# A two-layer graph network: a copy ahead of the sigmoids on ScalarE, a product one place earlier on VectorE, and three scans moved to the opening

### What is the reference?

```python
m1_s, m1_v = _cg_tp(msg_s, msg_v, y0, y1, ...)       # msg = table[src] + table[dst]
a = m1_s @ W_alpha; a = where(a > 0, a, 0.2 * a); a = sum(a * alpha_dot)
amax = segment_max(a, dst); ex = exp(a - amax[dst])
val_s = m1_s @ Ws_val
val_v = einsum(m1_v, Wv_val) * sigmoid(val_s @ Wg)   # the gate
val_s = sigmoid(val_s)
m2_s, m2_v = _cg_tp(val_s, val_v, y0, y1, ...)
hs, hv = m2_s @ Ws_vlin, einsum(m2_v, Wv_vlin)       # stored, then weighted by ex and summed over dst
```

### What does the change do?

On ScalarE, in each stage, the copy of the turned head block (`t2` to `MT2`) comes ahead of the two sigmoids. On VectorE, in each stage, `crossed0` comes ahead of `scaled`, so that `scaled` is directly followed by `mixed_dots`. Two scans, a memset and a reduce that depend on the destinations alone are taken from behind the stages to the opening.

```diff
--- before.py
+++ after.py
@@ -1165,8 +1165,8 @@
 
             def stage0(t, total):
                 weigh0(t + 1, total, 1)
+                copies(t + -2, total, "t2", TR2, MT2, "c2", "h")
                 squash(t + -1, total)
-                copies(t + -2, total, "t2", TR2, MT2, "c2", "h")
                 copies(t, total, "t1", TR1, MT, "c1", "e1")
                 weigh2(t + -1, total)
                 weigh0(t + 2, total, 0)
@@ -1465,6 +1465,18 @@
             dve.sem_inc(s_flag, 1)
 
             dve.sem_inc(s_tab0, 1)
+            def back(ap):
+                n = ap.shape[-1]
+                last = ap[:, n - 1:n]
+                return bass.AP(last.tensor, last.offset, [list(ap.ap[0]), [-ap.ap[-1][0], n]])
+
+            scan = nc.vector.tensor_tensor_scan
+
+            dve.wait_ge(s_p["tr"], 5)
+            nc.vector.memset(last_seg[:, NC - 1:NC], 0.0)
+            ch.count(scan(first_seg, brk[:, 0:NC], brk[:, 0:NC], 0.0, ALU.min, ALU.min))
+            ch.count(scan(back(last_seg[:, 0:NC - 1]), back(brk[:, 1:NC]), back(brk[:, 1:NC]), 0.0, ALU.min, ALU.min))
+            ch.count(nc.vector.tensor_reduce(ends[:, 1, 0:1], brk[:, 1:NC], AX.X, ALU.min))
             dve.wait_ge(s_y, 16)
             dve.wait_ge(s_tab0d, 160)
 
@@ -1625,8 +1637,8 @@
                 ups = gated_up(t + -1, total)
                 parts = products0(t + 1, total, joined)
                 done = summed(t + -1, total, ups)
+                crossed0(t + 1, total, parts)
                 scaled(t + -1, total, done)
-                crossed0(t + 1, total, parts)
                 dots = mixed_dots(t + -1, total)
                 bent_sums(t + -1, total)
                 mixed_rest(t + -1, total, dots)
@@ -1637,20 +1649,10 @@
                 rest_of_v0(t + 1, total, parts, crosses)
             loop_steps(dve, Q, NS, False, 1, 2, stage0)
             ch.restart()
-
-
-            def back(ap):
-                n = ap.shape[-1]
-                last = ap[:, n - 1:n]
-                return bass.AP(last.tensor, last.offset, [list(ap.ap[0]), [-ap.ap[-1][0], n]])
-
-            scan = nc.vector.tensor_tensor_scan
             general = dve.value_load(flag[0:1, 0:1], min_val=0, max_val=EP)
             with dve.If(general == 0):
                 for h in range(H):
                     ins = ch.count(scan(gmax[:, h, :], brk[:, 0:NC], alog[:, :, h], NEG, ALU.add, ALU.max))
-                    if h == 0:
-                        ch.count(nc.vector.tensor_reduce(ends[:, 1, 0:1], brk[:, 1:NC], AX.X, ALU.min))
                 ch.wait()
                 for h in range(H):
                     ch.count(scan(back(gmax[:, h, :]), back(brk[:, 1:NC + 1]), back(gmax[:, h, :]), NEG, ALU.add, ALU.max))
@@ -1663,9 +1665,6 @@
                 dve.sem_inc(s_ends, 1)
                 places_all = dstf[:, :].rearrange("p (s k) -> p s k", s=NS1)
                 ch.count(TT(places_all, places_all, ax(nbase[:, :], (1, NS1), (0, 2 * Q1)), ALU.add))
-                nc.vector.memset(last_seg[:, NC - 1:NC], 0.0)
-                ch.count(scan(first_seg, brk[:, 0:NC], brk[:, 0:NC], 0.0, ALU.min, ALU.min))
-                ch.count(scan(back(last_seg[:, 0:NC - 1]), back(brk[:, 1:NC]), back(brk[:, 1:NC]), 0.0, ALU.min, ALU.min))
                 dve.wait_ge(s_erow, 1)
                 er = edge_rows
                 ch.step(nc.vector.tensor_copy(er[:, :, :].rearrange("h i p -> h (i p)"), E1[0:H, 0, :]))
```

### What did one profiled run look like?

The page is one execution under the profiler, slowest core; times in us unless marked ns, Lnnn a source line. Parts: engine busy times, 40 slices in busy tenths (PEclk is TensorE's granted clock), DMA queues, the critical chain, the costliest instruction groups (busy, mean ns, idle before and its releaser), DMA issues. The chain is left out here.

```text
span 3863.4 us, 96593 instructions
## 1 busy us (share of the span) xinstructions
PE 3508.7 (91%) x21340; PEld 2636.8 (68%) x21340; DVE 3558.7 (92%) x12738; ACT 3055.4 (79%) x11217; POOL 2490.6 (64%) x2474
## 2 busy tenths in 40 slices
PE   4999999999999999999999975996999999999997
PEld 3888888888888888888888865885333333333335
DVE  5999999999999999999999997885999999999995
ACT  4888888888888888888888864774787777887774
POOL 1777777776777777776776720110777777777772
PEclk8999999999999999999999997997999999999999
DMA  4333333333333333333333338992334334444334
GB/s 110 92 95 92 94 92 95 90 90 90 91 90 90 92 91 90 90 91 89 91 91 91 90 91 265 273 273 79 92 96 95 95 94 95 95 96 96 93 95 115
DMA packets 296922, 411.02 MB, mean 106 GB/s; under 512 B 98580, under 2 KB 231572, under 8 KB 296596
## 3 DMA queue, kind: packets, MB, share of 16 engines
q0 software_dynamic: 127568, 211.04, 24.7%
q1 hardware_dynamic: 169284, 199.21, 16.1%
HBM read 309.09 MB, written 100.94 MB: 106 GB/s over the span
## 5 line engine op out<-in xcount | busy, mean ns | idle before, releaser
L654 POOL DMA_INDIRECT ACC<-src_tab,idx x784 | 775.2, 989 | 414.1 <-issue 202.0
L654 POOL DMA_INDIRECT TAB<-dst_tab,idx x784 | 807.4, 1030 | 256.0 <-issue 236.8
L721 POOL DMA_INDIRECT ACC<-hid_tab,idx x784 | 807.3, 1030 | 243.9 <-issue 243.0
L800 PE MATMUL TR<-ident,M 128*128 128x128 f32 x4704 | 664.3, 277 | 97.9 <-DVE M L1532 89.4
L800 PEld LDWEIGHTS TR<-ident,M 128*128 128x128 f32 x4704 | 520.6, 141 | 191.2 <-DVE M L1532 189.2
L1126 ACT ACTIVATE MT<-TR 128x768 f32<-128x768 f32 x784 | 610.6, 861 | 3.5 <-PE TR L800 3.5
L1115 ACT ACTIVATE ACC<-W,ACC 128x64 f32<-128x64 f32 x2352 | 597.0, 360 | 0.0
L849 PE MATMUL HP<-w_hv,MT 128*128 128x128 f32 x3136 | 520.0, 288 | 0.0
L824 PE MATMUL E<-w_mv,MT 128*128 128x128 f32 x3136 | 477.0, 275 | 0.0
L824 PEld LDWEIGHTS E<-w_mv,MT 128*128 128x128 f32 x3136 | 436.9, 191 | 0.0
L1309 ACT ACTIVATE ACC<-TR,y 128x128 f32<-128x128 f32 (+1 forms) x1568 | 418.8, 552 | 7.1 <-PE TR L984 7.0
(11 more groups left out here) (279 smaller groups left out, 7837.8 us busy)
## 6 DMA issues: line engine op xcount, KB each, us to landing
h_tab<-ACC SPq DMA_DIRECT2D x392, 160.0 KB
SC<-h_tab SPq DMA_DIRECT2D x50, 640.0 KB, 5.0
TAB<-h_tab SPq DMA_DIRECT2D x48, 640.0 KB, 5.2
ACC<-in_e64T SPq DMA_DIRECT2D x98, 256.0 KB
ACC<-src_tab,idx POOLq DMA_INDIRECT x784
TAB<-dst_tab,idx POOLq DMA_INDIRECT x784
ACC<-hid_tab,idx POOLq DMA_INDIRECT x784, 3.7
agg_tab<-ACC POOLq DMA_DIRECT2D x49, 240.0 KB, 4.1
```

The costliest lines, as they stand in the source:

```text
L654: pool.indirect_dma_start(tile[:, v.slot8, g, :], None, table.ap(), bass.IndirectOffsetOnAxis(ap=idx[:, v.sslot, c:c + 1], axis=0))\
L721: pool.indirect_dma_start(gat1[:, v.slot8, g, :], None, hid_tab.ap(), bass.IndirectOffsetOnAxis(ap=idx[:, v.sslot, c:c + 1], axis=0))\
L800: ins = nc.tensor.transpose(to[:, b * G + g, :], Mt[:, g, lo:lo + w], ident[:, :])
```

### How fast was the old version?

| what | value |
|---|---|
| time, median of 3 runs | 3863.42 us (3862.84 to 3863.81) |
| profiled execution: its time, its span | 3865.0 us, 3863.4 us |
| busy: TensorE, VectorE, ScalarE, GpSimd | 91%, 92%, 79%, 64% |
| first addition of rows (L1481) of block 0, of block 391 | starts at 86.46 us, 2286.24 us |
| the three moved operations: reduce L1653, scans L1667, L1668 | 0.94, 1.79, 1.76 us |
| VectorE idle in the opening, ahead of L1481 (waits for gathered rows) | 17.85 us |
| wait of L1506 on VectorE for ScalarE's L1115, 600 to 2000 us | 31 times, 9.8 us in all |

### What was predicted before the run?

The prediction took VectorE, whose operations follow almost without a gap, to bound the first layer. Stages at +0.01 us each, +4 us, and scans at -4 us made no change likeliest, 3862 us; range 3838 to 3876 us.

### Faster or slower?

About level: a run takes 0.38% more time than it did.

The changed kernel took 3879.07 us (median of 8 runs, 3876.38 to 3881.50) against 3864.19 us of the kernel before in the same series. The ratio is 1.0038, 95% interval 1.0027 to 1.0049: slower by 0.38%, and above the forecast range. What was moved to the opening are two scans and a reduce with a memset, where the title speaks of three scans.

What follows compares the result with a forecast made beforehand.

Steps and rivals of the forecast that it cites:

- a new cycle: In each stage, from L1619 over ScalarE to the gate product L1574: sets the stage and takes back some 0.06 us of 0.075.
- The gain on VectorE: In each stage, L1587 starts only 0.40 us behind L1574 with nothing between them: 0.075 us less, 29 us over 392 stages.
- The loss by late sigmoids: At the gate product, sigmoids behind the copy signal at some 2.52 us after L1619; VectorE reaches L1574 after 2.43 to 2.51 us.
- The 0.06 us: In each stage, what the path from L1619 over ScalarE to L1574 takes back of the 0.075 us.
- The extra 0.2 us: At the loop's end, once in eight stages: VectorE loses some 0.2 us more to late ScalarE, 0.025 us per stage.
- The way named to the slower side: In the stages, the copy holds every gate product by 0.1 us: about 3873 us; chance of slower 0.27.
- the faster side's 3832 us: In the stages, sigmoids are in time and the 0.075 us stay: some 3832 us; chance of over 0.2% faster 0.37.
- The scans, forecast as -4 us: Scans and reduce leave VectorE's path behind the stages for an opening where it idles 17.85 us: -4 us.

### Why was the prediction wrong?

**The names.** In each stage VectorE makes a sum (L1556), then the gate product (L1574, which also needs ScalarE's two sigmoids), then the product's first reader (L1587); the cross product (L1512) stood between the last two and was moved ahead of the gate product. L1619 is VectorE's operation near the stage's end for which ScalarE waits before it starts its own stage. The loop has eight stages in its body, called its places. Line numbers are those of the kernel before. Means by stage are of stages 16 to 375.

**The main cause.** The changed kernel took 3879.07 us against 3864.19 us, where the prediction had no change. ScalarE's new order makes the two sigmoids end after the moment at which VectorE could start the gate product. In seven of the eight places of the loop the product then starts 0.033 us after the second sigmoid's end, in the mean 0.102 us later behind the sum than before (0.581 against 0.479 us). With this order alone the kernel took 3903.18 us, 1.0090 of the kernel before; taken out of the changed kernel alone, it brought the ratio from 1.0038 down to 0.9920 (3838.40 us). With the same order but half the copy ahead of the sigmoids, they ended 0.26 us ahead of the product and the kernel took 3835.47 us, 0.9913. Half a copy is also less work for ScalarE, but with the sigmoids first it has the whole work and the kernel takes as little. So what costs is the lateness past VectorE's own pace, a threshold, and not that something stands ahead.

**What bounds the kernel: right.** The prediction named the stages as bound by VectorE, and a new cycle (L1619 releases ScalarE, whose chain ends in the sigmoids, which release the gate product) as what would set them. It does: from L1619 to the gate product the prediction had 2.52 us, and in four of the eight places it is 2.52 us.

**The gain on VectorE, forecast as 0.075 us per stage: right in size.** With VectorE's order alone a stage took 5.556 us against 5.626, 0.070 us less, and the kernel 0.7% less. Beside ScalarE's new order it still brings 0.055 us (5.724 to 5.669 us), because it lies behind the gate product. In the first place behind the loop's jump it does not appear: with VectorE's order alone the reader starts 0.479 us behind the product there and not 0.393, as a register instruction that carries the wait stands between them, and in the changed kernel 0.526 us, as the product itself takes 0.40 us there and not 0.36.

**The loss by late sigmoids, the step that failed.** It was forecast as 0.06 us in every stage and another 0.2 us once per eight stages, 0.085 us in the mean, and measured 0.102 us. The 0.06 us held in five places: the product was 0.04 to 0.09 us late, 0.064 us in the mean. The extra 0.2 us did not come: in the place right behind the jump the product was late by only 0.04 us. The prediction took ScalarE to be 0.53 us late there and set 0.32 us that VectorE already loses against it. But 0.53 us is the whole step from the copy of the head scalars to the next operation; elsewhere this step takes 0.17 us, so ScalarE is late by 0.35 us, and VectorE's 0.32 us cover nearly all of it.

In its place stood a loss that the prediction did not have. It took ScalarE's answer to L1619, 0.38 us from start to start, from one ordinary stage. In two places, the second behind the jump and the last ahead of it, ScalarE has register instructions to run once the semaphore has come: the answer takes 0.54 us (0.47 before) and 0.46 us, and the product was 0.23 and 0.15 us late. Before, 0.56 to 0.58 us of slack ahead of the gate product hid that. The remaining place was 0.12 us late, of which the sigmoids explain 0.066 us. The rest shows in the three kernels with exactly this program on VectorE (the changed one, the one with the sigmoids first again and the one with two half copies), not with VectorE's order alone and not with half the copy, where VectorE's program has a memset more in the opening. No run here shows what it is. By the sigmoids alone the loss is 0.095 us in the mean. That 0.085 came so near to it is luck: the two places that were not foreseen cost 0.03 us per stage in the mean, and the jump that was foreseen at 0.025 us cost nothing beyond the others.

**The balance of two terms of like size.** Forecast: -0.075 + 0.085 = +0.01 us per stage, +4 us, with everything else in the stage at nothing. Measured: -0.070 between the product and its reader, +0.102 ahead of the product and +0.013 elsewhere make +0.045 us; over all 391 stages it is +0.043 us, +16.9 us. The 13 us between forecast and measurement are thus made up of 0.017 us in the loss, 0.005 in the gain and some 0.01 put at nothing. Of the last, 0.010 us lie between the gate product's reader and the reduce behind it: in three places the reader takes 0.387 us, before 0.351 to 0.365 us. Neither ScalarE's nor VectorE's order does that much alone, nor do the parts add up to the change: stages of +0.098 us (ScalarE's order alone), -0.070 (VectorE's alone) and -0.003 (scans alone) give +0.025 us, 7 us short of what the whole change cost; the ratios multiply to 1.0006 against 1.0038. What makes the parts meet so is not shown. A range up to 3876 us left 0.035 us per stage for all this. The way named to the slower side (the copy holds every gate product by 0.1 us, 3873 us) had the right mechanism and the right lateness, but its time does not follow from its terms: (-0.075 + 0.1) times 392, less the 4 us of the scans, gives 3869 us. In the same way the faster side's 3832 us is 3830 us by its terms.

**The scans, forecast as -4 us: half right.** They do leave VectorE's path, 4.1 us, and cost nothing in the opening. But the wait behind the carry, where VectorE jumps out of its branch, grew from 4.11 to 5.85 us. With the scans alone moved it was 5.91 us, with the scans left and either order changed 3.72 us. Net some 2 us.

### What carries over to other kernels?

An engine that idles 0.7 us per stage may still have no room ahead of one of its results: what counts is the slack of that result at its reader (0.55 to 0.7 us here), against the length of what is put ahead of it (0.69 us) and in every place of the unrolled loop, not in one stage. Try each part of a change that touches two engines alone: here VectorE's order was worth -0.7% and ScalarE's +0.9%. Do not expect them to add up: here 7 us of the 17 that the stages lost appear only with the parts together. When a filler stands ahead of a waiting operation, the list of waits can miss the wait; compare the start of the reader with the end of the writer.

### What did the runs show of the hardware that was not expected?

- A wait costs by where it stands. VectorE's gate product (L1574) waits for three semaphores: the sum's and one other stand in an instruction of their own ahead of it, the sigmoids' on the product itself. Behind the sum the product starts 0.133 us after the sum's end (that instruction takes 0.05 us), while its reader, whose wait for it stands on the reader itself, starts 0.035 us after its end. An estimate from these figures: with the sum's wait on the product itself, the product would start some 0.38 us behind the sum, and a cross product between them, with which it is 0.48 us, would win almost nothing; no run tests it. The Trainium skill, "Perfetto Trace Analysis", section "Identifying Dependency Chains", says that an instruction that waits on several engines may get such instructions put ahead of it; the trace agrees, and adds a price of 0.1 us for the one that ends last.
- Eight more operations in ScalarE's loop of eight stages (292 recorded instructions from one round to the next, against 284 to 286) made its jump back take 2.76 us instead of 0.53 us, from the copy ahead of it to the operation behind it. The Trainium skill, "Runtime: NRT & Kernel Launch", section "Instruction fetch mechanics", says that a taken branch whose target is outside the two blocks of 256 instructions held on chip has to fetch it first; by that rule it hangs on where the loop begins whether 286 or 292 instructions lie in two blocks or in three, and a few more can tip it. The trace agrees: the queue of instructions carried 147 packets from 600 to 2000 us with the added operations, one of them in every jump, and none without. No run here shows where the blocks lie.
